# Two tokens a partition, a bias by broadcast, score products over four token quarters, and tile 2 placed earlier, in a fused attention and expert block

**Profile.** The page is one execution under the profiler, slowest core; times in us unless marked ns, Lnnn a source line. Parts: engine busy times, 40 slices in busy tenths (PEclk is TensorE's granted clock), DMA queues, the critical chain, the costliest instruction groups (busy, mean ns, idle before and its releaser), DMA issues.

```text
span 161.4 us, 3623 instructions; the slowest of 8 cores (160.5 to 161.4 us)
## 1 busy us (share of the span) xinstructions
PE 151.7 (94%) x1426; PEld 140.9 (87%) x1426; DVE 87.2 (54%) x220; ACT 81.9 (51%) x152; POOL 84.1 (52%) x82
## 2 busy tenths in 40 slices
PE   6899979689999999999999999889999999999993
PEld 5568768579989999998998999779999999999992
DVE  6378985854977543673961454966233515313342
ACT  3154967875947992594389236172322303222420
POOL 5204499099389996877994955100422233333330
PEclk9999999999999999999999999999999999999999
DMA  6899999999700000000000000001000000000001
GB/s 85 208 304 309 297 265 295 268 281 276 240 3 4 0 0 6 0 0 4 0 0 4 2 0 4 0 27 40 4 0 0 0 4 0 0 0 4 0 0 65
DMA packets 6898, 12.10 MB, mean 75 GB/s; under 512 B 737, under 2 KB 1762, under 8 KB 6882
## 3 DMA queue, kind: packets, MB, share of 16 engines
q1 hardware_dynamic: 6738, 11.75, 25.6%
q10 hardware_dynamic: 144, 0.13, 0.2%
HBM read 11.36 MB, written 0.52 MB: 74 GB/s over the span
## 4 chain that ended last, share of the span: by engine, by line
PE 83%; DVE 5%; ACT 4%; DMA 4%; issue 2%; SPq 1%; DVEq 0%
PE hb L1193 38%; PE scores L1238 10%; PE y L1238 8%; PE scores L1036 5%; DMA w_att<-weights 4%; PE hb L1020 4%; PE ops L1132 2%; PE ops L1036 2%; PE scores L1101 2%; PE hb L1036 2%; PE y L1221 1%; PE scores L1221 1%; PE ops L1142 1%; PE ops L1045 1%; PE pa L1193 1%
## 5 line engine op out<-in xcount | busy, mean ns | idle before, releaser
L1193 PE MATMUL hb<-xt,w_hi 128*128 128x256 f32 x336 | 55.2, 286 | 0.0
L515 POOL TENSOR_TENSOR w_lo<-loaded,w_hi 128x512 fp32r<-128x512 f32 (+3 forms) x36 | 47.1, 1328 | 10.1 <-ACT w_hi L259 10.1
L533 POOL TENSOR_TENSOR g<-g,spread 128x512 f32<-128x512 f32 x21 | 27.1, 1289 | 47.6 <-ACT g L353 33.3
L1193 PEld LDWEIGHTS hb<-xt,w_hi 128*128 128x128 f32 x336 | 45.9, 189 | 0.5
L1193 PE MATMUL hb<-xt,w_lo 128*128 128x256 f32 x168 | 33.5, 280 | 0.0
L806 DVE TENSOR_TENSOR g_lo<-hb,g_hi 128x512 fp32r<-128x512 f32 (+1 forms) x25 | 16.7, 670 | 25.5 <-ACT g_hi L364 25.4
L353 ACT ACTIVATE g<-hb 128x512 f32<-128x512 f32 (+1 forms) x25 | 14.4, 576 | 25.8 <-PE hb L1193 16.9
L364 ACT ACTIVATE g_hi<-hb 128x512 fp32r<-128x512 f32 (+1 forms) x25 | 14.5, 579 | 24.6 <-PE scores L1238 10.5
L1193 PEld LDWEIGHTS hb<-xt,w_lo 128*128 128x128 f32 x168 | 25.8, 189 | 0.0
L800 DVE TENSOR_TENSOR hb<-hb,g 128x512 f32<-128x512 f32 x21 | 14.7, 698 | 19.9 <-POOL g L533 14.1
L259 ACT ACTIVATE w_hi<-loaded 128x512 fp32r<-128x512 f32 (+3 forms) x36 | 21.6, 642 | 0.0
(11 more groups left out here) (159 smaller groups left out, 246.2 us busy)
## 6 DMA issues: line engine op xcount, KB each, us to landing
loaded<-weights SPq DMA_DIRECT2D x33, 256.0 KB, 5.8
w_att<-weights SPq DMA_DIRECT2D x4, 256.0 KB, 6.0
loaded<-weights SPq DMA_DIRECT2D x1, 384.0 KB, 7.1
loaded<-weights SPq DMA_DIRECT2D x1, 368.0 KB, 7.0
loaded<-weights SPq DMA_DIRECT2D x1, 352.0 KB, 7.7
xs<-x SPq DMA_DIRECT2D x2, 128.0 KB, 2.9
xs<-x SPq DMA_DIRECT2D x1, 256.0 KB, 7.9
out<-xs SPq DMA_DIRECT2D x1, 256.0 KB, 2.2
```

What stands on the lines that cost most here:

```text
L515: tt(w_lo[:, piece_cols(k)], loaded[k][:], w_hi[:, piece_cols(k)].bitcast(F32), ALU.subtract).then_inc(piece_lo_p, 1)
L533: tt(gates_of(k)[0], gates_of(k)[0], spread[UNITS[k][1]][:].rearrange("p q t -> p (q t)"), ALU.mult).then_inc(scaled_done, 1)
L1193: last = mm(bank[:, q * PT:(q + 1) * PT], w[:, first:first + P], xt[p][:, part, k2, :], start=w is w_hi and part == 0 and k2 == 0, stop=w ...
```

**Old kernel.**

- time, median of 3: 163.31 us (163.29 to 163.57)
- the profiled execution: its time, its span: 163.23 us, 161.4 us
- granted TensorE clock, all cores: 0.998 to 1.000
- TensorE busy with products: 151.7 us, 94%
- VectorE / ScalarE / GpSimd busy: 87.2 / 81.9 / 84.1 us
- score products: 256 product instructions, 4.3 + 1.5 us
- transposes of attention through `perm`: 16 instructions, 2.5 us
- fillers on the identity, at the start: 12 instructions, 5.1 us

**Task.**

```python
# x: 4096 tokens x 256. Each token attends over its own 16 heads of 16 columns.
def attn(x):
    q, k, v = split((x @ W_qkv).reshape(b, s, 3, 16, 16))
    w = softmax(einsum("bshd,bsHd->bshH", q, k) / 4)
    return einsum("bshH,bsHd->bshd", w, v).reshape(b, s, 256) @ W_out + b_out

def ffn(x):                       # 16 experts of 176, one shared MLP of 352
    c = gate(x)                   # sigmoid scores, best 2 of 4 groups, best 4 experts, normalised
    g = silu(x @ W1[e].T) * (x @ W3[e].T) * c[e]
    return sum_e(g @ W2[e].T) + (silu(x @ Ws1.T) * (x @ Ws3.T)) @ Ws2.T

x = x + attn(layernorm(x))
x = x + ffn(layernorm(x))
```

**Change tried.**

- x is read and written with two neighbouring tokens in a partition: one transfer of 256 KB for tiles 0 and 1 and one for 2 and 3, instead of two of 128 KB and one of 256 KB. Tile t now holds every second token of its half.
- The bias is broadcast to all partitions by its transfer, behind four weight transfers. The product with a row of ones that spread it, and the copy from PSUM, are gone, and with them two waits.
- `dots` goes through all four 32-row quarters in turn, where it took quarters 0 and 1 and then 2 and 3. Quarters 0 and 1 write one half of the PSUM partitions and 2 and 3 the other, and the halves change over at the second turn.
- `att_transposed` uses the transpose instruction with `perm` in place of an ordinary product with it.
- Tile 2's first steps (`n1_transposed`, `qk`, `values`, `dots`) are moved ahead, between those of tiles 0 and 1. For this, its transpose gets a place in the bank `pa`, and the lists of all engines are reordered.

```diff
-        n1t_at = [ops[:, t % 2 * D:t % 2 * D + D] for t in range(TILES)]
+        n1t_at = [ops[:, :D], ops[:, D:], pa[:, :D], ops[:, D:]]
...
-        x_v, out_v = x.rearrange("(t p) d -> t p d", p=P), out.rearrange("(t p) d -> t p d", p=P)
+        x_v = x.rearrange("(n p t) d -> n p (t d)", p=P, t=2)
+        out_v = out.rearrange("(n p t) d -> n p t d", p=P, t=2)
...
-            sp.dma_start(xs[0], x_v[0]).then_inc(x_in[0], 16)
-            sp.dma_start(xs[1], x_v[1]).then_inc(x_in[1], 16)
+            sp.dma_start(xs_all[:, :2 * D], x_v[0]).then_inc(x_in[0], 16)
             load(0)
             load(1)
             load(2)
-            sp.dma_start(bias_row, b_out[None, :]).then_inc(bias_in, 16)
-            for n in range(3, 7):
+            load(3)
+            sp.dma_start(bias[:], b_out[None, :].broadcast_to([P, D])).then_inc(bias_in, 16)
+            for n in range(4, 7):
                 load(n)
...
-            def bias_spread():
-
-                pe.wait_ge(consts, 4)
-                pe.wait_ge(bias_in, 16)
-                mm(hb[0][:, D:], ones, bias_row, start=True, stop=True).then_inc(bias_ps, 1)
-
...
-                for j in (0, 2):
-                    if j:
+                for turn in range(2):
+                    if turn:
                         pe.wait_ge(score_ps, 2 * t + 1)
-                    for i in range(4):
-                        for u in range(2):
-                            half, place = (i % 2, 2 * (i // 2) + u) if t < TURNED_ON_TENSOR else (u, i)
-                            for b in range(2):
-                                quarter, four = slice(PAD * (j + b), PAD * (j + b) + PAD), slice(8 * i + 4 * u, 8 * i + 4 * u + 4)
-                                at = b * BANK + (2 * j + place) * ROWS64
-                                last = mm(scores_of[t][64 * half:64 * half + 64, at:at + ROWS64], qkvt_of[t % 2][quarter, 0, four, :],
-                                          qkvt_of[t % 2][quarter, 1, four, :], start=True, stop=True)
+                    for n in range(4):
+                        for q in range(4):
+                            half = turn ^ q // 2
+                            i, u = (2 * (n // 2) + half, n % 2) if t < TURNED_ON_TENSOR else (n, half)
+                            quarter, four = slice(PAD * q, PAD * q + PAD), slice(8 * i + 4 * u, 8 * i + 4 * u + 4)
+                            at = q % 2 * BANK + (4 * (q // 2) + n) * ROWS64
+                            last = mm(scores_of[t][64 * half:64 * half + 64, at:at + ROWS64], qkvt_of[t % 2][quarter, 0, four, :],
+                                      qkvt_of[t % 2][quarter, 1, four, :], start=True, stop=True)
                     last.then_inc(score_ps, 1)
...
-                    last = mm(at_t[:, k * P:(k + 1) * P], att[:, k * P:(k + 1) * P], perm[:], start=True, stop=True)
+                    last = nc.tensor.transpose(at_t[:, k * P:(k + 1) * P], att[:, k * P:(k + 1) * P], perm[:])
...
-            for n in range(4):
+            for n in (0, 1, 2, 0):
                 filler(n)
             n1_transposed(0)
-            filler(0)
-            n1_transposed(1)
+            filler(1)
             qk(0, 0)
             qk(0, 1)
-            filler(1)
+            n1_transposed(1)
             values(0)
-            bias_spread()
+            qk(1, 0)
             dots(0)
+            qk(1, 1)
             values(1)
-            qk(1, 0)
             v_grouped(0)
             scores_turned(0, 0)
-            qk(1, 1)
             scores_turned(0, 1)
             attended(0, 0)
             attended(0, 1)
             dots(1)
             att_transposed(0)
             v_grouped(1)
+            n1_transposed(2)
             projection(0)
             scores_turned(1, 0)
+            qk(2, 0)
             scores_turned(1, 1)
             attended(1, 0)
             n2_transposed(0)
             attended(1, 1)
+            qk(2, 1)
             up(0, 0)
-            up(0, 1)
             att_transposed(1)
             projection(1)
+            up(0, 1)
+            values(2)
+            n2_transposed(1)
             g_transposed(0)
+            up(1, 0)
+            n1_transposed(3)
+            dots(2)
+            comb_spread(0)
             down(0)
-            n2_transposed(1)
-            comb_spread(0)
-            up(1, 0)
+            v_grouped(2)
             up(1, 1)
-            n1_transposed(2)
             up(2, 0)
-            qk(2, 0)
+            qk(3, 0)
             g_transposed(1)
```

More of the change, by code:

```diff
@@ L246, in _ @@
             sp.wait_ge(y_done, 1)
[L247 removed]
+            sp.dma_start(out_v[0], xs_all[:, :2 * D].rearrange("p (t d) -> p t d", d=D)).then_inc(y_out, 16)
             sp.wait_ge(y_done, 2)
[L249 removed]
+            sp.dma_start(out_v[1, :, 0], xs[2]).then_inc(y_out, 16)
             sp.wait_ge(y_out, 16 * 3)
@@ L290, in values_grouped @@
                 if t == 0:
-                    act.wait_ge(consts, 8)
+                    act.wait_ge(consts, 7)
                 for u in range(2):
@@ L369, in _ @@
             qk_out(0, 0)
+            qk_out(0, 1)
             n1_out(1)
-            qk_out(0, 1)
             values_out(0)
-            bias_out()
+            qk_out(1, 0)
             split_piece(0)
+            split_piece(1)
             values_out(1)
-            qk_out(1, 0)
+            qk_out(1, 1)
             values_grouped(0)
             softmax_exp(0, 0)
-            qk_out(1, 1)
             softmax_exp(0, 1)
-            split_piece(1)
             split_piece(2)
@@ L385, in _ @@
             at_out(0)
+            n1_out(2)
             values_grouped(1)
             split_piece(5)
+            softmax_exp(1, 0)
             x1_out(0)
-            softmax_exp(1, 0)
             split_piece(6)
@@ L393, in _ @@
             split_piece(7)
+            qk_out(2, 0)
+            router_exp(0)
+            at_out(1)
+            qk_out(2, 1)
+            silu(0)
+            x1_out(1)
             split_piece(8)
-            router_exp(0)
-            silu(0)
-            at_out(1)
             split_piece(9)
+            n2_hi(1)
+            values_out(2)
             split_piece(10)
+            g_split(0)
             split_piece(11)
-            g_split(0)
-            x1_out(1)
             split_piece(12)
@@ L404, in _ @@
             split_piece(13)
-            n2_hi(1)
+            n1_out(3)
+            silu(1)
             spread_out(0)
+            router_exp(1)
             split_piece(14)
-            silu(1)
-            router_exp(1)
-            n1_out(2)
+            split_piece(15)
+            softmax_exp(2, 0)
+            values_grouped(2)
+            split_piece(16)
+            split_piece(17)
             g_split(1)
-            qk_out(2, 0)
+            qk_out(3, 0)
+            softmax_exp(2, 1)
@@ L413, in _ @@
+            split_piece(18)
+            split_piece(19)
             silu(2)
[L414 to L417, removed]
             spread_out(1)
-            split_piece(17)
-            split_piece(18)
+            split_piece(20)
             g_split(2)
-            n1_out(3)
+            split_piece(21)
+            qk_out(3, 1)
             silu(3)
-            split_piece(19)
-            values_grouped(2)
-            softmax_exp(2, 0)
@@ L427, in _ @@
             g_split(3)
-            softmax_exp(2, 1)
             silu(4)
-            split_piece(20)
-            split_piece(21)
+            values_out(3)
             split_piece(22)
             split_piece(23)
-            qk_out(3, 0)
             split_piece(24)
+            split_piece(25)
+            split_piece(26)
+            split_piece(27)
+            g_split(4)
             silu(5)
-            g_split(4)
             at_out(2)
+            split_piece(28)
+            split_piece(29)
@@ L439, in _ @@
             silu(6)
             g_split(5)
-            split_piece(25)
-            values_out(3)
+            x1_out(2)
+            split_piece(30)
             g_split(6)
[L444 to L447, removed]
             silu(7)
-            split_piece(29)
-            split_piece(30)
+            silu(8)
             g_split(7)
+            n2_hi(2)
+            g_split(8)
             split_piece(31)
-            silu(8)
@@ L454, in _ @@
-            x1_out(2)
-            n2_hi(2)
+            silu(9)
             split_piece(32)
+            softmax_exp(3, 0)
             split_piece(33)
-            silu(9)
-            g_split(8)
-            softmax_exp(3, 0)
             values_grouped(3)
             g_split(9)
-            split_piece(34)
             softmax_exp(3, 1)
             silu(10)
+            split_piece(34)
+            g_split(10)
             silu(11)
-            g_split(10)
+            split_piece(35)
             g_split(11)
@@ L476, in _ @@
             n2_hi(3)
+            g_split(13)
             spread_out(2)
-            g_split(13)
             router_exp(3)
@@ L483, in _ @@
             spread_out(3)
+            g_split(15)
```

(182 more changed lines are left out.)

37 lines of the change are left out of this document (9 added, 28 removed).

**Effect.** Slower: a run takes 2.0% more time than it did.

| | before | changed |
|---|---|---|
| time, median | 163.30 us (163.07 to 163.57, 4 runs) | 166.51 us (165.57 to 166.75, 4 runs) |
| ratio | | 1.0199, 95% interval 1.0179 to 1.0219 |
| the profiled execution: its time, its span | 163.23, 161.4 us | 165.57, 163.8 us |
| granted clock, by core | 0.998 to 1.000 | 0.979 to 1.000 |
| TensorE busy | 151.7 us | 150.8 us |

A forecast was written before the change was run, and what follows sets the result against it. The prediction took TensorE to bound the kernel, busy nearly without a break from 40 us on. Gaps 1.5, transposes 0.9, bias 0.4 and score products 0.8 sum to 3.6 us off 163.3 us: 159.7 us, range 157.5 to 161.8 us.

The forecast's parts named there:

- The spread of the bias goes, so 0.4 us is saved: Product spreading the bias, 0.62 us on the chain, goes; counted as 0.4 us since score products also wait for VectorE's transposes.
- The start gains nothing, the first long wait is for attention weights: Kernel start: no gain, since TensorE's first long wait, until about 8 us, is for weights behind as many bytes as before.
- 3.6 us of gains in all, 2.1 us from less work and 1.5 us from gaps: Whole kernel: 1.5 + 0.9 + 0.4 + 0.8 = 3.6 us off 163.3 us, giving 159.7 us.
- Tile 2's products fill the gaps, 1.5 us: TensorE from 20 to 40 us: tile 2's products move into its idle gaps, winning back 1.5 of 2.7 us.
- The gap between 100 and 110 us stays: Routing for tiles 2 and 3: TensorE's gap of 1.3 us between 100 and 110 us stays.
- Transposes save 0.9 us, score products 0.8 us: Four tiles: two transpose instructions for four save 0.9 us; overlapping score quarters save 0.8 us, nothing if 21 ns rate bounds.
- Slower, if the larger x transfer and tile 2's steps delay tiles 0 and 1: Tiles 0 and 1 delayed 3.3 us against 2.1 us saved, no gap filled: about 164.5 us; chance of slower 0.06.

**Why the prediction was wrong.**

**The main cause.** The change put the addition of the bias at the head of GpSimd's list and made it wait for a transfer that was issued behind four weight transfers. These are the lines of the change that did it, in GpSimd's list:

```diff
-                    pool.wait_ge(bias_done, 1)
+                    pool.wait_ge(bias_in, 16)
...
+            add_bias(0)
             inverse_deviation(0, 0)
             inverse_deviation(0, 1)
             split_piece(0)
             split_piece(1)
-            add_bias(0)
```

The transfer landed 10.0 to 11.3 us into the run (6.9 to 8.2 us after its issue). The inverse deviations of the first norm stood behind that addition in the list; all of ScalarE's scaled copies of q, k and v wait for those, and TensorE for the copies. TensorE stood still for 2.9 to 4.4 us, and on five of eight cores of the profiled execution the granted clock then fell from 2.4 to 1.2 GHz for several microseconds. Moving that one addition behind the two inverse deviations, with all else as changed, took the kernel from 166.5 to 160.9 us, 1.5% under the 163.4 us of before.

**The sum as it was.** By spans of cores at full clock, the rest of the change is worth 157.0 against 161.1 us, 4.1 us less. The wait costs about the same 4 us: with eight fillers put into it, so that only the clock was kept, the spans were 161.0 us and the time 163.4 us, as before the change. The fall of the clock costs the remaining 3.1 us, 166.5 against 163.4 us. So -4.1 + 4.0 + 3.1 = 3.0 us, and 3.2 us were measured. As each figure is the difference between two neighbours in one row of kernels, this agreement proves little; the check that is independent of it is the bias part alone, put on the kernel before: it cost 7.4 us, against the 7.1 us of the wait and the clock. That it comes so near may be in part chance, since there the waits were up to 5.4 us and the clock fell on all eight cores.

**"The spread of the bias goes, so 0.4 us is saved": the step that failed.** It priced the product that was taken out, and did not ask what now waits for the transfer in its place. Both facts could be read beforehand: the addition ahead of `inverse_deviation(0, 0)` in GpSimd's part of the change, and, in the page of before, a landing 6 us after issue for transfers of 256 KB behind others. In the kernel before, GpSimd first used the bias at 20.2 us, after two pieces of weights, so a landing at 11 us would have come 9 us ahead of its use there. The Trainium skill (PSUM — Partial Sum Buffer, Engine vs sequencer instructions) says that ScalarE's, VectorE's and GpSimd's queues are strictly first in, first out; the trace agrees, as GpSimd computed nothing between its memory fills and 10.7 us on core 4, though the variances it wanted next were ready at 6.0 us.

**"The start gains nothing, the first long wait is for attention weights": wrong.** In the kernel before, the transfer of those weights took 5.9 us, but TensorE waited only 0.6 us for it on the slowest core; the prediction took the length of the transfer for a wait. In the changed kernel TensorE started on the first weights at 6.0 us, and the first long wait was for the bias. The start did not stay as it was, it lost 4 us.

**The clock was not in the sum at all.** The kernel before had 1.00 throughout, and nothing was put in for the case that it falls. The fall added 3.1 us to the 4 us of the wait: the four instructions of the value product of tile 0 took 2.07 us in place of 1.13 us. The Trainium skill (TensorE: Matmul & The Clock Gate, What's actually happening) describes a gate that gives TensorE half the clock pulses when it has been idle; the 0.50 in the windows after the wait agrees.

**"3.6 us of gains in all, 2.1 us from less work and 1.5 us from gaps": near in sum, by luck.** With the addition moved, the undisturbed cores show 4.1 us of gains, but not these terms. TensorE's busy time fell by 3.5 us in the mean (151.3 to 152.3 us before, 147.7 to 148.8 us after) and its time without work by 0.7 us (9.4 to 8.7 us). Of the 3.5 us the rows name 0.9 us for the transposes, 0.7 us for the product that spread the bias, and 0.9 us for 504 instructions of the `up` products, whose number did not change (88.7 to 87.8 us); why these got shorter no run shows.

**"Tile 2's products fill the gaps, 1.5 us": mis-sized.** TensorE's idle time from 20 to 40 us went from 2.7 us to 1.0 us once the wait for the bias was off the path (core 3 before, core 1 of the kernel with the addition moved). From 10 to 20 us it grew from 0.4 to 1.3 us, though, as work that had stood there was done ahead of it or later. Over the whole span 0.7 us was left.

**"The gap between 100 and 110 us stays": right,** 1.3 us before and 1.2 us with the addition moved.

**"Transposes save 0.9 us, score products 0.8 us": the second term mis-sized.** Together, on the kernel before, they saved 0.6 us (0.3 to 0.8). As time of TensorE the transposes were sized rightly, 2.5 to 1.6 us, but some of it came back as waits for VectorE and ScalarE. The score products account for 0.2 us at most (5.8 to 5.6 us of busy time): 32 of them take 0.67 us in either order, 21 ns each. The prediction had named that bound, and put its middle above it. The Trainium skill (TensorE: Matmul & The Clock Gate, Wait — 56ns, not 53.3ns?) gives a floor of about 25 ns from start to start of small products; these rows show 21 ns, so the figure doesn't hold for them, and the measurement decides.

**"Slower, if the larger x transfer and tile 2's steps delay tiles 0 and 1": the wrong culprit.** With both kept and the addition moved the kernel is faster than before. With neither, and the bias part alone, it is 7.4 us slower.

**What to carry to other kernels.**

Before pricing what a change takes out, go through each engine's list from the top and ask of every new or moved wait when its event comes, and what stands behind it: one addition with slack of its own, at the head of a list, held four engines. A transfer is needed early when the first call that waits for it stands early in its engine's list, even if its result isn't. A wait early in a kernel costs its length and may cost the clock as well; fillers that keep TensorE busy brought back the second part and not the first, 3.1 of 7.1 us here.

**What the runs showed of the hardware.**

- The clock does not follow from the length of one wait alone. In the changed kernel, waits of 2.9, 3.5 and 3.9 us left it at 1.00 and waits of 4.1 to 4.4 us were followed by 0.50. With the bias part alone on the kernel before, all eight cores fell to 0.50, after waits of 1.7 to 5.4 us at this place. With the bias's transfer ahead of the weights, waits of 2.1 to 3.0 us were followed by 0.50 and waits of 1.7 and 1.9 us were not. With the addition moved, at the later wait for ScalarE, 1.6 us was followed by 0.50 and 1.5 us was not.
- Moving the broadcast of 128 KB to the head of the queue delayed TensorE's start on the attention weights from 6.2 to 8.7 us on core 7, where 128 KB at the 280 GB/s that the transfers reached from 20 to 30 us in the kernel before would be 0.5 us (an estimate). Why it costs so much was not tried.
- A third level of the granted clock was met, 0.81, from 11 us to the end. It came to cores in pairs: in one run cores 0, 1 and 4 to 7 had it and cores 2 and 3 ran at 0.989 and 1.000. The Trainium skill (TensorE: Matmul & The Clock Gate, Seeing it yourself) describes a limiter at 13/16, 0.8125, that takes a whole die; the level agrees, and the pairs within a die differ from it. What sets it off is open. With the addition moved it was in all of the first four runs and in none of the later four, which were on another chip. The kernel before, with other work order, had it in 4 of 16 runs and then in none of 9; the kernel with the transposes and the score order alone had it in 1 of 7, and the one with the early bias transfer in 1 of 8.
